# A new timetable for the projections of the last attention

## What was changed

The steps at which each part of a tile's preparation is done come from lists, one for the first batch, one for the second and one for the third and fourth. Of the first batch the projections keep their steps, the root is one step sooner, the scaling of queries and keys two steps sooner and their turn three. The second batch's projections begin 3 steps sooner, those of the third and fourth 12 steps sooner and 6 apart instead of 3; their scaling and value projections are 3 apart instead of 2 and 1. The turned output (a_f) lies in the first batch's part of the stage's input, which is no longer read by then, instead of the buffer of the rotation's products, so the waits between the two fall away. Within a step the order of the operations is the old one, but for the root, which now stands ahead of the square.

```diff
-    KEYS_AT, PROJ_AT, V_AT, O_AT, A_AT, OUT_AT = 23, 0, 16, 29, 55, 58
+    def tile_at(s, stage):
+        for b in range(BATCH):
+            for t in range(TB):
+                if s == (b - 1) * PER_BATCH + stage[min(b, 2)][t]:
+                    return b * TB + t
+        return None
+    def of_projection(after):
+        return [[at + after for at in tiles] for tiles in ((0, 3, 6, 9), (-3, 0, 3, 6), (-12, -6, 0, 6))]
+    O_AT, A_AT, OUT_AT = 29, 55, 58
+    PROJ, PRODUCTS, ROTATE, SUMS, CENTRE, SQUARE, SQUARE_SUMS = (of_projection(after) for after in (0, 1, 2, 4, 5, 6, 7))
+    ROOT_AT = 16, 14, 14
+    SCALE, SHIFT, HIGH, LOW, KEYS = ([[16 + 2 * t + after for t in range(TB)]] + [[15 + 3 * t + after for t in range(TB)]] * 2
+                                     for after in range(5))
+    VALUES = [[16 + t for t in range(TB)]] + [[17 + 3 * t for t in range(TB)]] * 2
...
-        pa, pb_, a_f = products[:, 0, :], products[:, 1, :], products
+        pa, pb_, a_f = products[:, 0, :], products[:, 1, :], c.HT[:, :, 0:SEQ]
...
                 def copy_a(n):
-                    act.wait_ge(s_r, min(b + 3, BATCH) * TB)
...
                 def cos_products(n):
-                    if n // TB >= 3:
-                        dve.wait_ge(s_y, (n // TB - 2) * 2)
...
                 def sin_products(n):
-                    if n // TB >= 3:
-                        pool.wait_ge(s_y, (n // TB - 2) * 2)
...
-                    if i == 17 and b < BATCH:
-                        inverse(b)
-                    if tile_at(s, 18, 2) is not None and b == 0:
-                        finish_q(tile_at(s, 18, 2))
-                    if tile_at(s, 20, 2) is not None and b == 0:
-                        low_q(tile_at(s, 20, 2))
-                    if tile_at(s, V_AT, 1) is not None:
-                        read_v(tile_at(s, V_AT, 1))
+                    if b < BATCH and i == ROOT_AT[min(b, 2)]:
+                        inverse(b)
+                    if tile_at(s, SCALE) is not None and tile_at(s, SCALE) < TB:
+                        finish_q(tile_at(s, SCALE))
+                    if tile_at(s, LOW) is not None and tile_at(s, LOW) < TB:
+                        low_q(tile_at(s, LOW))
+                    if tile_at(s, VALUES) is not None:
+                        read_v(tile_at(s, VALUES))
```

More of the change, by code:

```diff
@@ L1934, in attention2 @@
             pairs.append(("first", turned_first(s)))
[L1935 to L1938, removed]
-        if tile_at(s, V_AT, 1) is not None:
-            singles.append(("v", tile_at(s, V_AT, 1)))
+        if tile_at(s, KEYS) is not None:
+            pairs.append(("keys", tile_at(s, KEYS)))
+        if tile_at(s, PROJ) is not None:
+            singles.append(("qk", tile_at(s, PROJ)))
+        if tile_at(s, VALUES) is not None:
+            singles.append(("v", tile_at(s, VALUES)))
         if group_at(s, O_AT) is not None:
@@ L2135, in _ @@
                         turn_q("first", grp, s_trq)
[L2136 to L2141, removed]
+                    if tile_at(s, KEYS) is not None:
+                        turn_keys(tile_at(s, KEYS))
+                    if tile_at(s, PROJ) is not None:
+                        project("qk", tile_at(s, PROJ))
+                    if tile_at(s, VALUES) is not None:
+                        project("v", tile_at(s, VALUES))
                     if group_at(s, O_AT) is not None:
@@ L2226, in _ @@
                         copy_q("first", turned_first(s), s_trq, s_qe)
[L2227 to L2230, removed]
-                    if i == 17 and b < BATCH:
+                    if tile_at(s, KEYS) is not None:
+                        copy_keys(tile_at(s, KEYS))
+                    if b < BATCH and i == ROOT_AT[min(b, 2)]:
                         root(b)
-                    if tile_at(s, 20, 2) is not None:
-                        high(tile_at(s, 20, 2))
+                    if tile_at(s, SQUARE) is not None and tile_at(s, SQUARE) < TB:
+                        square(tile_at(s, SQUARE))
+                    if tile_at(s, HIGH) is not None:
+                        high(tile_at(s, HIGH))
                     for k in range(KD):
@@ L2371, in _ @@
                         copy_o(group_at(s, GROUP - 1 + SECOND + LAG))
[L2372 to L2384, removed]
-                        inverse(b)
-                    if tile_at(s, 18, 2) is not None and b == 0:
-                        finish_q(tile_at(s, 18, 2))
-                    if tile_at(s, 20, 2) is not None and b == 0:
-                        low_q(tile_at(s, 20, 2))
-                    if tile_at(s, V_AT, 1) is not None:
-                        read_v(tile_at(s, V_AT, 1))
+                    if tile_at(s, PROJ) is not None:
+                        if tile_at(s, PROJ) % TB == 0:
+                            tables_of(tile_at(s, PROJ) // TB)
+                        read_qk(tile_at(s, PROJ))
+                    if tile_at(s, PRODUCTS) is not None:
+                        cos_products(tile_at(s, PRODUCTS))
+                    if tile_at(s, SUMS) is not None:
+                        head_sums(tile_at(s, SUMS))
+                    if tile_at(s, CENTRE) is not None:
+                        centre(tile_at(s, CENTRE))
+                    if tile_at(s, SQUARE_SUMS) is not None:
+                        square_sums(tile_at(s, SQUARE_SUMS))
+                    if b < BATCH and i == ROOT_AT[min(b, 2)]:
+                        inverse(b)
+                    if tile_at(s, SCALE) is not None and tile_at(s, SCALE) < TB:
+                        finish_q(tile_at(s, SCALE))
+                    if tile_at(s, LOW) is not None and tile_at(s, LOW) < TB:
+                        low_q(tile_at(s, LOW))
+                    if tile_at(s, VALUES) is not None:
+                        read_v(tile_at(s, VALUES))
                     if group_at(s, O_AT) is not None:
@@ L2452, in _ @@
                 for s in range(FIRST_STEP, NP - PER_BATCH):
[L2453 to L2465, removed]
+                    if tile_at(s, PRODUCTS) is not None:
+                        sin_products(tile_at(s, PRODUCTS))
+                    if tile_at(s, ROTATE) is not None:
+                        rotate(tile_at(s, ROTATE))
+                    if tile_at(s, SQUARE) is not None and tile_at(s, SQUARE) >= TB:
+                        square(tile_at(s, SQUARE))
+                    if tile_at(s, SCALE) is not None:
+                        scale(tile_at(s, SCALE))
+                        gains(tile_at(s, SCALE), 0)
+                    if tile_at(s, SHIFT) is not None:
+                        gains(tile_at(s, SHIFT), 1)
+                    if tile_at(s, LOW) is not None:
+                        low(tile_at(s, LOW))
 def sandwich(nc, x, a_wa, a_wb, a_wo, b_w, b_wo, b_cos, b_sin, m0_w, m0_gate, c_wq, c_wkv, c_wo, c_bias, c_bo, c_gain,
```

## The program it belongs to

```python
q = (layernorm(x, ln_q_g, ln_q_b) @ Wq + bq).reshape(b, c, HEAD, HD).transpose(0, 2, 1, 3)
kv = (layernorm(x, ln_kv_g, ln_kv_b) @ Wkv + bkv).reshape(b, c, 2, HEAD, HD)
k = kv[:, :, 0].transpose(0, 2, 1, 3)
v = kv[:, :, 1].transpose(0, 2, 1, 3)
q = apply_rotary(q * HD ** (-0.25), x)
k = apply_rotary(k * HD ** (-0.25), x)
qn = layernorm(q, ln_h_g, ln_h_b)
kn = layernorm(k, ln_h_g, ln_h_b)
logits = jnp.einsum('bhqd,bhkd->bhqk', qn, kn) / jnp.sqrt(jnp.float32(HD))
att = jax.nn.softmax(logits, axis=-1)
a = jnp.einsum('bhqk,bhkd->bhqd', att, v)
return a.transpose(0, 2, 1, 3).reshape(b, c, d) @ Wo + bo
```

## Baseline

| what | us |
|---|---|
| time before, median of 3 runs (2694.68 to 2700.75) | 2698.27 |
| the profiled execution's own span | 2695.4 |
| of it: first batch prepared (first projection's read to first scores) | 1891.4 to 1933.8 |
| steps of the first batch (its first scores to the second's) | 1933.8 to 2012.6 |
| steps of the second batch | 2012.6 to 2100.3 |
| steps of the third batch | 2100.3 to 2188.1 |
| steps of the fourth batch (to the end of the last maximum) | 2188.1 to 2253.6 |
| TensorE busy in 2013 to 2093, of 80 | 65.36 |
| VectorE busy there | 56.52 |
| ScalarE busy there | 49.63 |
| GpSimd busy there | 34.99 |
| TensorE busy in 1891 to 1934, of 43 | 23.05 |
| granted TensorE clock there | 0.68 |

### Its profile

One profiled execution on the slowest core, in us unless ns is written; L12 is line 12 of the kernel. 1 busy time (PEld: TensorE's weight loads), 2 busy tenths in 40 slices (PEclk: granted clock), 3 DMA queues, 4 the chain that ended last, 5 costly groups with the idle time before them and its releaser, 6 DMA issues. The chain is left out here.

```text
span 2695.4 us, 41001 instructions
## 1 busy us (share of the span) xinstructions
PE 2339.6 (87%) x12100; PEld 1563.0 (58%) x12100; DVE 1625.2 (60%) x5263; ACT 1304.8 (48%) x3691; POOL 1294.8 (48%) x1301
## 2 busy tenths in 40 slices
PE   5999999996899999999999589992677887699992
PEld 5888888895455555555555456551333343566661
DVE  5766767666766766766776443335767763653334
ACT  3444444444556656655656344432266575343332
POOL 2444544441555555555655258881544310038883
PEclk8999999998999999999999679995799999699996
DMA  5000000011000000000000635553000000515555
GB/s 173 1 16 16 16 16 16 16 52 42 2 1 1 1 1 1 1 1 1 1 1 1 256 55 86 86 84 98 0 0 1 1 1 1 206 36 87 86 86 121
DMA packets 72817, 112.25 MB, mean 42 GB/s; under 512 B 11504, under 2 KB 59632, under 8 KB 72240
## 3 DMA queue, kind: packets, MB, share of 16 engines
q0 software_dynamic: 30336, 42.73, 10.1%
q1 hardware_dynamic: 42304, 67.34, 7.3%
HBM read 80.69 MB, written 36.32 MB: 43 GB/s over the span
## 5 line engine op out<-in xcount | busy, mean ns | idle before, releaser
L1221 POOL TENSOR_TENSOR b_sm<-b_sm,b_rden 128x128 f32<-128x128 f32 (+3 forms) x512 | 355.1, 719 | 355.4 <-DVE b_rden L1174 355.4
L1114 ACT ACTIVATE b_sm<-b_sm,b_mn 128x128 f32<-128x128 f32 (+3 forms) x512 | 286.1, 571 | 22.7 <-DVE b_mn L1166 21.5
L1105 ACT ACTIVATE b_pt<-b_t 128x128 f32<-128x128 f32 (+3 forms) x512 | 195.8, 439 | 142.9 <-PE b_t L1043 142.8
L1166 DVE CUSTOM_DVE_ANT_0 b_sm<-b_f,maskB 128x128 f32<-128x128 f32 (+3 forms) x512 | 233.6, 489 | 2.9 <-issue 1.8
L1033 PE MATMUL b_f<-b_k,b_q 64*128 64x128 f32 (+3 forms) x1024 | 209.6, 485 | 29.0 <-DVE b_prod L1155 14.5
L1155 DVE SCALAR_TENSOR_TENSOR b_prod<-b_f,b_sin 32x512 f32<-32x512 f32 x320 | 219.7, 687 | 4.3
L2321 DVE TENSOR_REDUCE c_nm<-c_first 128x2 f32<-128x1024 f32 x128 | 155.6, 1221 | 86.8 <-PE c_first L2054 86.6
L1591 POOL DMA_INDIRECT XN<-rows,m_slots x158 | 157.3, 995 | 94.1 <-issue 47.5
L1043 PE MATMUL b_t<-ident,b_sm 128*128 128x128 f32 x1280 | 193.3, 281 | 1.1 <-ACT b_pt L1105 0.8
L1043 PEld LDWEIGHTS b_t<-ident,b_sm 128*128 128x128 f32 x1280 | 142.4, 141 | 87.5 <-issue 60.3
L537 POOL TENSOR_TENSOR a_q<-a_prod 128x512 f32<-128x512 f32 x64 | 81.7, 1276 | 230.3 <-DVE a_prod L425 230.3
(11 more groups left out here) (327 smaller groups left out, 5342.6 us busy)
## 6 DMA issues: line engine op xcount, KB each, us to landing
WM<-in_m_w_dram SPq DMA_DIRECT2D x4, 3072.0 KB, 16.8
WM<-in_m_w_dram SPq DMA_DIRECT2D x4, 2432.0 KB, 14.1
acc<-in_zeros_dram SPq DMA_DIRECT2D x3, 2176.0 KB, 16.3
n_part<-acc SPq DMA_DIRECT2D x12, 512.0 KB, 7.7
a_wa<-in_a_wa_dram SPq DMA_DIRECT2D x8, 512.0 KB, 4.1
b_w<-in_b_w_dram SPq DMA_DIRECT2D x1, 3072.0 KB, 10.3
XN<-rows,m_slots POOLq DMA_INDIRECT x158, 2.9
X<-in_x_dram SPq DMA_DIRECT2D x4, 512.0 KB, 5.7
```

The costliest lines, as they stand in the source:

```text
L1105: act.activation(pt[:, M % 2, head, 0:t + 1, t * P:(t + 1) * P], back_bank(("t", S, head))[:, 0:keys(t)].rearrange("p (k n) -> p k n", n=P ...
L1114: act.activation(sm[:, s, 0:keys(t)], sm[:, s, 0:keys(t)], ACT.Exp, scale=-1.0, bias=mn[:, s:s + 1], accum_out=den[:, s:s + 1]).then_inc(s ...
L1166: dve.tensor_tensor_reduce(sm[:, s, 0:keys(t)], front_bank(("s", S, head))[:, 0:keys(t)], mask[:, SEQ - keys(t):SEQ], 1.0, -3 * NEG, ALU.a ...
L1221: pool.tensor_tensor(sm[:, s, 0:keys(t)], sm[:, s, 0:keys(t)], rden[:, s:s + 1].to_broadcast([P, keys(t)]), ALU.mult).then_inc(s_pn, 1)
```

## On the chip

Slower: a run takes 1.2% more time than it did.

The changed kernel took 2730.53 us (median of 4 runs, 2728.32 to 2732.15) against 2698.1 us before (median of 4, 2694.68 to 2700.75): a ratio of 1.012, 95% interval 1.0105 to 1.0136. It is slower by 32 us, 1.2%.

A forecast was written before the change was run, and what follows sets the result against it. Two limits were taken to alternate: the scores-exponentials chain in steady steps and, before the first scores, the first batch's finishing chain. +9 us there and -2 us in the steps net +7 us: 2705 us, range 2692 to 2714.

The forecast's parts named there:

- the steady steps sum to -2 us: Attention's steady steps: two added projections in each of two batches, savings in the third and wider spacing together give -2 us.
- its price of a projection, 1.98 us: Steady steps: a query-key projection occupies TensorE for 1.98 us.
- at most 9 were counted back: Steady steps: savings of 1.5 to 2.5 us per departed projection, plus 2 to 4 us from wider spacing.
- The projections at steps 20 and 26: First and second batch's steps: each projection received costs 1.98 us and a wait for the shared bank's read.
- 1.5 to 2.5 us for each of the two: Third batch's steps: two projections instead of four, each one gone saves about 1.5 to 2.5 us.
- The wider spacing of the finishing: Steady steps: finishing tiles further apart gives back 2 to 4 us.
- a ring of about 5.3 us: First batch's finishing: turn, key copy, high parts and low part follow one another, about 5.3 us per tile.
- 6 us for three rings: First batch's finishing, ahead of the first scores: three such closed rings cost 6 us more.
- 2 forecast: First batch's finishing: value projections released later on VectorE delay the first key turn by an estimated 2 us.
- 1 forecast: Ahead of the first scores: turning the first queries is no longer overlapped, costing 1 us.
- The second batch's first projection ahead of the scores: Ahead of the first scores: this projection costs 2 us there, which the first steps give back.

## Review

### Why the prediction was wrong

The kernel took 2730.5 us where 2705 had been forecast with 2714 as the upper end. The attention lost 31.3 us: 12.0 ahead of the first row maximum (the preparation of the first batch) and 19.3 from the first maximum to the last (the steps). The main cause has three parts, each measured by a kernel that has it alone or lacks it. The first batch's new order alone cost 10.4 us (9.5 ahead of the first maximum, 0.9 in the steps). The projections begun 3 steps sooner alone cost 10.5 (2.1 and 8.4, the 8.4 at a lower TensorE clock). Putting the projections of the third and fourth batch, which had come up to another 9 steps sooner, back won 7.5 (0.7 and 6.8). By the medians of the kernels' times the three are 7.4, 10.1 and 9.2 of 32.4 us. No part of the new timetable was shown to pay.

- **The step that failed: "the steady steps sum to -2 us".** They lost 19.3 us. The prediction has no term for TensorE's clock; its price of a projection, 1.98 us, comes from steps at 1.00, and before the change all steps of the second and third batch ran at that level. With only the projections of the second to fourth batch begun 3 steps sooner, the steps took 326.5 us against 318.1. The second batch's granted clock fell from 1.00 to 0.94, and its matmuls, equal in number, kept TensorE busy for 76.5 us instead of 72.1. Where the same matmuls ran in the same order at 0.74 instead of 1.00, four steps took 13.1 us instead of 10.1. In the changed kernel the second batch's steps ran at 0.93 and TensorE's busy time grew by 6.2 us; the steps with the lower clock, 4 to 7 and 12 to 19, took 4.8 us of the 12.4 lost there. The Trainium skill, page "TensorE: Matmul & The Clock Gate", gives in its section "Terms" the penalty as the time at the reduced rate times the share of pulses left out. Here 100.2 us at a mean of 0.93 are 14 us at the lower level (1.2 GHz), so by that rule an estimated 7 us; the 6.2 us of the trace come close. The -2 does not follow from the prediction's own terms either: four projections at 1.98 us or more make at least 7.9, and at most 9 were counted back, which leaves -1.1 at the lowest. That slip is small beside the 19.3.
- **The projections at steps 20 and 26 cost more than they freed.** The first two projections of the third and fourth batch came to stand in these steps of the batch ahead of them. The prediction priced each at 1.98 us and a wait, and expected the third batch's steps to save 1.5 to 2.5 us for each of the two that left them. With these projections put back to steps -3 and 0 (counted from the first step of the batch in whose steps they were projected before), steps 20 to 27 fell by 6.4 us in the first batch and 7.0 in the second, at a clock of 1.00 with them and without, so a pair costs 6.4 to 7.0 us where its own TensorE time is about 4. All steps fell by 6.8 us, since work came back in steps 28 to 31 and 0 to 7. The third batch's steps took 88.5 us against 87.8: steps 0 to 11, which the projections had left, were 2.9 us shorter, steps 12 to 31 were 3.5 longer.
- **The wider spacing of the finishing gave nothing back that can be seen.** The prediction counted 2 to 4 us. With the third and fourth batch's projections put back, the steps took 330.6 us with the wider spacing and 332.6 with the old; with the first batch's order put back as well, 334.2 and 326.5. The kernels' medians differ by a gain of 1.3 us in the first pair and a loss of 2.5 in the second. The effect is not settled.
- **The first batch's new order cost about 10 us, as the prediction had worked out in kind and nearly in size.** It had said that the copy of one tile's turned keys, put ahead of the next tile's high parts on ScalarE, closes a ring of about 5.3 us: the copy waits for the turn of its tile, that for the tile's low and high parts, and these stand behind the copy of the tile before. That held: key copies were 5.4 us apart after, 3.3 before. Forecast were 6 us for three rings; the three intervals grew by 6.2, and with the key turns alone one step later the preparation fell by 7.6, from 54.9 to 47.3 us. With the new order alone and all else as before, the first key copy came 1.6 us later (2 forecast), the time from the last key copy to the first maximum grew by 1.7 (1 forecast), and the preparation took 52.4 us against 42.9, the steps 319.0 against 318.1. The Trainium skill, page "TensorE: Matmul & The Clock Gate", table at its head, calls ScalarE's, VectorE's and GpSimd's queues "strict FIFO"; the trace agrees: ScalarE sat idle for 3.17 us with the next tile's high parts, whose inputs were ready by then, behind the copy that it waited for.
- **The second batch's first projection ahead of the scores costs 2.1 us, and the first steps do not give it back.** The prediction priced it at 2 us and let the first steps return it. With only the projections 3 steps sooner the preparation took 45.0 us against 42.9. The first eight steps took 18.4 us against 17.2, steps 8 to 11 were 1.1 us shorter: together no gain.
- **The turned output in the input's buffer shows no cost.** With it and the first batch's new order as the only changes, the second batch's steps took the 87.8 us of before.

What stays open is why the clock falls when the projections begin 3 steps sooner. That it does is seen in every trace: in the eight kernels with sooner projections the second batch's granted clock was 0.91 to 0.95, in the three with the old steps 0.98 to 1.00. But the rows show that TensorE's own idle time is not enough to tell. With only the projections 3 steps sooner, in steps 8 to 11 of the second batch TensorE was busy for 5.3 of 7.7 us, and for 7.1 of 9.7 before; the lower level came in steps 12 to 15 and 20 to 23. For the 17 us ahead of the fall in steps 20 to 23, that kernel and the one with the first batch's new order alone started the same matmuls at the same distances, and only the former lost the clock. Nor does a list of steps fix it: with the lists of before, steps 8 to 11 of the third batch took 9.7 us at 1.00 in one trace and 11.2 at 0.90 in another. The 1.5 us by which the fourth batch's steps got shorter are chance of that kind, since the kernel before ran the first four of them at 0.78 and the kernel with the new first batch alone took the same 61.1 us as the changed one. Adding a score matmul to each step was no cure: the second batch's clock was 0.95 in the changed kernel and 0.98 in the old one, with 9.5 us between them.

### What to carry to other kernels

In a software pipeline where each engine works through a list of steps, a step number is an order on an engine: check for every operation moved one step whether it now stands ahead of the work that feeds its own successor. The ring that this closed here cost 6.2 us, and undoing it won 7.6. Moving work of the busiest engine between steps does not reduce it: two projections put into steps that were already full cost 6.4 to 7.0 us there for about 4 us of TensorE's time. And treat a granted clock of 1.00 as a property of the timetable and the execution that it was read from: when an estimate rests on it, put a price on losing it, here 3 us for four steps.

### What was not expected of the hardware

A shift of projections by 3 steps, with no more work, took TensorE's granted clock in the second batch from 1.00 to 0.94. One of its falls came after 17 us in which TensorE started the same matmuls at the same distances as in another kernel that kept 1.00. More matmuls did not raise the clock reliably: with one extra score matmul in each step the kernel before fell from 1.00 to 0.98 in the same steps.
